# The second layer's streamed operands moved 64 bytes in their buffer

**Trace summary.** How to read it: one execution, slowest core, us unless ns; L and a number is a source line. 1 busy time by engine, 2 the same in 40 slices (tenths; PEclk the granted TensorE clock), 3 DMA queues, 4 the chain that set the end, 5 groups by cost and what they waited for, 6 DMA issues and landing times.

```text
span 2434.4 us, 40051 instructions
## 1 busy us (share of the span) xinstructions
PE 2412.9 (99%) x14608; PEld 2165.5 (89%) x14608; DVE 2277.6 (94%) x3683; ACT 1487.2 (61%) x1571; POOL 1231.8 (51%) x524
## 2 busy tenths in 40 slices
PE   8999999999999999899999999999999999999999
PEld 8999999999999999888888888888888888888887
DVE  8999999999999999899999999999999999999997
ACT  7899999999999999744444344344334334334433
POOL 0000000000000000088998898889888888888987
PEclk9999999999999999999999999999999999999999
DMA  8888888888988988887767667676666666767663
GB/s 297 313 298 302 298 300 297 301 299 300 301 300 300 300 300 302 294 289 219 229 215 216 201 216 217 199 223 213 212 208 212 216 203 215 217 199 219 210 203 104
DMA packets 259029, 605.89 MB, mean 249 GB/s; under 512 B 85264, under 2 KB 117392, under 8 KB 258832
## 3 DMA queue, kind: packets, MB, share of 16 engines
q1 hardware_dynamic: 152064, 545.33, 67.9%
q10 hardware_dynamic: 106768, 58.01, 8.5%
HBM read 578.55 MB, written 24.71 MB: 248 GB/s over the span
## 4 chain that ended last, share of the span: by engine, by line
PE 97%; ACT 1%; DVE 1%; ACTq 1%; issue 0%; DMA 0%; POOL 0%; SPq 0%; DVEq 0%
PE ps L831 38%; PE ps L775 20%; PE ps L783 19%; PE ps L837 19%; PE ps L752 1%; PE ps L744 1%; ACT hi_ring L279 1%; ACTq L384 0%; ACT inc_ring L284 0%; DMA x_group<-x_t 0%; DVE ps L642 0%; DVE inc_ring L648 0%; POOL lo_ring L267 0%; ACT h_group L307 0%; PE ps L789 0%
## 5 line engine op out<-in xcount | busy, mean ns | idle before, releaser
L267 POOL TENSOR_TENSOR lo_ring<-inc_ring,hi_ring 128x1024 fp32r<-128x1024 f32 x512 | 1230.5, 2409 | 1189.2 <-ACT hi_ring L407 1175.2
L407 ACT ACTIVATE hi_ring<-inc_ring 128x1024 fp32r<-128x1024 f32 x512 | 542.3, 1062 | 837.3 <-DVE inc_ring L648 542.9
L831 PE MATMUL ps<-hi_ring,h_high 128*128 128x512 f32 x2044 | 796.3, 390 | 9.5 <-ACT hi_ring L407 9.5
L831 PE MATMUL ps<-hi_ring,xw_and_ones 128*128 128x512 f32 x2044 | 795.9, 389 | 0.0
L648 DVE TENSOR_TENSOR inc_ring<-adj_ring,ps 128x512 f32<-128x512 f32 x1024 | 657.0, 683 | 74.3 <-POOL lo_ring L267 71.2
L480 DVE TENSOR_TENSOR lo_ring<-adj_ring,hi_ring 128x1024 fp32r<-128x1024 f32 x512 | 623.0, 1219 | 49.2 <-ACT hi_ring L279 47.8
L642 DVE SCALAR_TENSOR_TENSOR ps<-adj_ring,ps 128x512 f32<-128x512 f32 x1024 | 658.8, 689 | 8.0 <-ACT ps L380 7.6
L775 PE MATMUL ps<-xw_and_ones,hi_ring 128*128 128x258 f32 x4096 | 580.5, 284 | 0.0
L783 PE MATMUL ps<-xw_and_ones,lo_ring 128*128 128x258 f32 x4096 | 578.5, 283 | 0.0
L279 ACT ACTIVATE hi_ring<-adj_ring 128x1024 fp32r<-128x1024 f32 x512 | 537.9, 1054 | 66.3 <-PE ps L783 55.3
L837 PE MATMUL ps<-lo_ring,h_high 128*128 128x512 f32 x2044 | 546.5, 389 | 0.3 <-POOL lo_ring L267 0.3
(11 more groups left out here) (74 smaller groups left out, 322.8 us busy)
## 6 DMA issues: line engine op xcount, KB each, us to landing
adj_ring<-adj_packed SPq DMA_DIRECT2D x1024, 512.0 KB, 4.4
x_group<-x_t SPq DMA_DIRECT2D x32, 256.0 KB, 3.9
x_group<-x ACTq DMA_DIRECT2D x16, 512.0 KB, 8.9
x_scratch<-x_group ACTq DMA_DIRECT2D x16, 512.0 KB, 6.1
x_group<-x_scratch ACTq DMA_DIRECT2D x64, 128.0 KB, 6.1
hlo_scratch<-h_lo ACTq DMA_DIRECT2D x15, 512.0 KB, 5.4
out<-x_group ACTq DMA_DIRECT2D x15, 512.0 KB, 5.5
xw_and_ones<-hlo_scratch ACTq DMA_DIRECT2D x7, 1024.0 KB, 11.2
```

What stands on the lines that cost most here:

```text
L267: nc.gpsimd.tensor_tensor(lo[:, s, :], inc[:, s % INCS, :], hi[:, s, :].bitcast(F32), ALU.subtract).then_inc(lo_ready, 1)
L407: nc.scalar.activation(hi[:, b % PARTS, :], inc[:, b % INCS, :], ACT.Copy).then_inc(hi_ready, 1)
L831: mm(acc2_t(q, f), part[:, JB * b + j, at:at + P], hi[:, b % PARTS, j * GW:(j + 1) * GW], start=b == 0 and j == 0 and part is hhi, stop=Fa ...
```

**Old kernel.**

| | before |
|---|---|
| median time | 2435.69 us |
| the profiled execution | 2436.13 us, span 2434.4 us |
| granted TensorE clock, mean | 0.998 of full speed |
| TensorE matmul busy | 2412.9 us (99%) |
| VectorE busy | 2277.6 us (94%) |
| ScalarE busy | 1487.2 us (61%) |
| GpSimd busy | 1231.8 us (51%), nearly all in the second layer |
| L831, matmuls on the high part | 4088, 389 to 390 ns each by the record |
| L837, matmuls on the low part | 2044, 389 ns each |

**Task.**

```python
# x: (8192, 256), adj: (8192, 8192), weight: (256, 256), all float32
h = relu(layernorm(x))
x = x + relu(adj @ (max(sign(h), 0) @ sign(weight).T))
h = relu(layernorm(x))
mask = (adj > 0).astype(float32)
head = mask / max(sqrt(sum(mask * mask, axis=-1)), 1e-12)
inc = adj + head
x = x + (inc @ h) / sum(inc, axis=-1)
```

**Patch.** The two rings become one buffer with 64 bytes to spare. The first layer uses it as before. The second layer's views `hi2` and `lo2` begin 16 values (64 bytes) later; ScalarE writes them, GpSimd reads and writes them and TensorE streams them there. As a slot of the second layer reaches 64 bytes into the next slot of the first, the first four splits wait for one more batch of the first layer. Weights stay where they were.

```diff
--- before.py
+++ after.py
@@ -24,6 +24,7 @@
 XTS = 4
 CH = JB * P
 SQ = 32
+SHIFT = 16
 LN_EPS = 1e-5
 NORM_EPS = 1e-12
 
@@ -60,8 +61,7 @@
         hhi = sb("h_high", [P, J, D], F32R)
         xw = sb("xw_and_ones", [P, J, D + 2], F32R)
         adj = sb("adj_ring", [P, SLOTS, BATCH])
-        hi = sb("hi_ring", [P, PARTS, BATCH], F32R)
-        lo = sb("lo_ring", [P, PARTS, BATCH], F32R)
+        parts = sb("part_rings", [P, 2 * PARTS * BATCH + SHIFT], F32R)
         inc = sb("inc_ring", [P, INCS, BATCH])
         xg = sb("x_group", [P, 2, TILES, D])
         h = sb("h_group", [P, TILES, D])
@@ -87,6 +87,10 @@
         deg2 = sb("degree2", [P, TILES])
         ps = ctx.enter_context(nc.psum_tensor("ps", [P, 8, 512], F32))
 
+        hi, lo = (parts[:, k * PARTS * BATCH:(k + 1) * PARTS * BATCH].rearrange("p (s e) -> p s e", s=PARTS)
+                  for k in range(2))
+        hi2, lo2 = (parts[:, SHIFT + k * PARTS * BATCH:SHIFT + (k + 1) * PARTS * BATCH]
+                    .rearrange("p (s e) -> p s e", s=PARTS) for k in range(2))
         h_rest = xw[:].rearrange("p j e -> p (j e)")[:, 0:J * D].rearrange("p (j d) -> p j d", d=D)
         masks = inc[:, 0, :].bitcast(U8).rearrange("p (s e) -> p s e", s=MASKS)
         counts = inc[:, 1, 0:GW].bitcast(U8).rearrange("p (s e) -> p s e", s=2)
@@ -264,7 +268,7 @@
             for n in range(0, K1 // PARTS):
                 for s in range(PARTS):
                     pool.wait_ge(hi_ready, K1 + PARTS * n + s + 1)
-                    nc.gpsimd.tensor_tensor(lo[:, s, :], inc[:, s % INCS, :], hi[:, s, :].bitcast(F32),
+                    nc.gpsimd.tensor_tensor(lo2[:, s, :], inc[:, s % INCS, :], hi2[:, s, :].bitcast(F32),
                                             ALU.subtract).then_inc(lo_ready, 1)
 
         @block.scalar
@@ -403,8 +407,8 @@
             def split2(g, b):
                 k = g * NB + b
                 act.wait_ge(inc_ready, JB * (k + 1))
-                act.wait_ge(parts_free, K1 + k + 1)
-                nc.scalar.activation(hi[:, b % PARTS, :], inc[:, b % INCS, :], ACT.Copy).then_inc(hi_ready, 1)
+                act.wait_ge(parts_free, K1 + max(k + 1, min(k + 2, PARTS)))
+                nc.scalar.activation(hi2[:, b % PARTS, :], inc[:, b % INCS, :], ACT.Copy).then_inc(hi_ready, 1)
 
             def group2(g, q, first=False, norms=2):
                 c = G - 1
@@ -829,13 +833,13 @@
                         for part in (hhi, h_rest):
                             at = f * P
                             mm(acc2_t(q, f), part[:, JB * b + j, at:at + P],
-                               hi[:, b % PARTS, j * GW:(j + 1) * GW],
+                               hi2[:, b % PARTS, j * GW:(j + 1) * GW],
                                start=b == 0 and j == 0 and part is hhi, stop=False, skip_group_check=True)
                 pe.wait_ge(lo_ready, K1 + k + 1)
                 for j in range(JB):
                     for f in range(KD):
                         ins = mm(acc2_t(q, f), hhi[:, JB * b + j, f * P:(f + 1) * P],
-                                 lo[:, b % PARTS, j * GW:(j + 1) * GW], start=False, stop=False,
+                                 lo2[:, b % PARTS, j * GW:(j + 1) * GW], start=False, stop=False,
                                  skip_group_check=True)
                 ins.then_inc(parts_free, 1)
 
```

**Estimate beforehand.** The prediction took TensorE to bound the second layer; 2.3 ns saved on each of 6,144 matmuls, about 14 us, off 2435.7 gave about 2422 us, with 2406 to 2437 as the range to hold it 8 times in 10.

**Outcome.** The edit cost 0.59% of the run time.

The kernel with the change takes 2449.61 us (2448.71 to 2450.3, 5 runs) against 2435.31 us (2434.49 to 2436.21, 5 runs): 1.0059 times as long, with a 95% interval of 1.0048 to 1.007. It is slower by 14 us, where the prediction had it faster by 14.

A forecast was written before the change was run, and what follows sets the result against it.

The forecast's parts named there:

- What bounds the kernel: Second layer: TensorE bounds it, its chain of waits only matmuls without a gap, 226.7 ns for each of 512 columns.
- the others would follow: Second layer: VectorE and GpSimd can keep up, at 2.58 and 2.41 us a batch against 2.70 for TensorE.
- the later wait of the first splits costs nothing: Start of second layer: later wait of the first four splits is free, since ScalarE there waits for VectorE anyway.
- That the place of the stream acts on each matmul: Second layer: where the streamed operand begins changes each matmul's time; estimated 2.3 ns saved for each of 6,144 matmuls.
- A gain of 2.3 ns: Second layer: estimated saving for each of 6,144 matmuls from moving the streams, about 14 us in all.
- the second layer's 13.3 ns: Second layer: 226.7 ns a matmul less 213.3 for 512 columns at 2.4 GHz, ascribed to each change of weights.
- the first layer's good place: First layer, batch 4, offsets 64 and 72: 118.1 ns a matmul where 258 columns take 107.5, so 10.6 ns extra.
- carrying a time from streams of 258 columns over to streams of 512: First layer's 120.0 against 118.1 ns, 1.9 ns a matmul by stream place, used to estimate the second layer's saving.
- The rival on the slower side: Second layer: 2048-byte streams off a boundary touch one more memory stretch, 1 ns more a matmul, near 2442 us; slower: 0.10.

**Why the prediction was wrong.**

**The cause of the 14 us.** TensorE bounds the second layer without a gap, and the change raised the time from one matmul to the next there from 226.7 to 228.9 ns, at the full granted clock. Over the 6,144 matmuls of that layer its stretch grew by 13.4 us, where the whole span grew by 13.5 and the median of the runs by 14.3. What raised it is the distance in memory between the streamed operand and the weights. With streams and weights both moved by 64 bytes the kernel takes 2435.35 us, as if nothing had been changed; with the weights alone moved it takes 2475.33 us and 233.3 ns a matmul; with the streams moved by 256 bytes in the place of 64 it takes 2435.5 us. With the padding and the later waits kept but the streams put back it takes 2434.93 us, so nothing else in the change costs anything.

**What bounds the kernel: right.** That TensorE alone sets the pace of the second layer, that the others would follow and that the later wait of the first splits costs nothing held. TensorE waited 9.5 us for ScalarE ahead of the second layer in both kernels, and its first matmul there starts at 1033.65 us, after 1033.50 before. VectorE and GpSimd gained idle time (ahead of GpSimd's operation 1199 us in all, after 1189). By the code, only three splits wait longer and not four.

**That the place of the stream acts on each matmul: right, with the sign wrong.** A gain of 2.3 ns was estimated and a loss of 2.2 ns came. That the two sizes are so near is chance: the 2.3 was a value between 1.9 ns, a difference inside the first layer, and 2.7 ns, by which the second layer's 13.3 ns exceed the 10.6 of the first layer's good place, and neither measures the second layer's move.

**The step that failed: carrying a time from streams of 258 columns over to streams of 512.** The prediction took from the first layer that offsets 64 and 72 cost 1.9 ns a matmul less than offsets 0 and 8, and used that for the second layer. The first layer's fact is real, if somewhat smaller: over 14 groups the recorded starts give 120.1 and 118.5 ns, 1.6 apart. And with the second layer's streams cut to 258 columns (each matmul done twice), the 64 bytes made a matmul 1.7 ns cheaper, 118.7 against 120.4 ns, and the kernel 21 us faster, 2507.84 against 2529.01 us. At the full 512 columns the same 64 bytes make it 2.2 ns dearer. So the effect of this distance depends on the length of the stream, down to its sign. A hint lay in the trace before: nearly all single distances in the first layer scatter between 113 and 130 ns by the recorded starts, in a sequence that repeats from group to group, while those of the second layer were all 226 or 227 ns. Four matmuls in a row of one batch there, with the same stream and with weights at the same place modulo 512, took 120, 122, 124 and 123 ns to the next start. So more than the place of the two operands sets such a distance, and an average over a sequence of them need not hold at another length.

**The rival on the slower side came out in its direction.** It had a chance of 0.10, and said that a stream moved off its boundary costs each matmul 1 ns or so more and ends near 2442 us. The end was 2449.61, and its reason was wrong as well: the streams may lie off that boundary at no cost at all, if the weights lie off it with them.

**A wrong picture of the 13.3 ns.** They were called the price of a change of weights, a fixed sum. They are not fixed. Beyond the 213.3 ns that 512 columns take at 2.4 GHz, a matmul costs 13.3 ns with streams and weights in step, 15.6 with the streams 64 bytes on, and 20.0 with the weights 64 bytes on. The Trainium skill, TensorE: Matmul & The Clock Gate, section "Step-by-step: what each phase is for", says that TensorE reads streams and weights through two independent ports, so that loading the next weights takes no read bandwidth from the running matmul. Such independence does not account for the times here: one and the same pair of operands takes 226.7 or 233.3 ns a matmul by how the two lie to each other. Whether read bandwidth is what they share was not measured. The same page, "Back-to-back issue gap", gives columns at 2.4 GHz plus about 2.5 ns as the gap of a matmul by itself, an estimate of 215.8 ns at 512 columns, with no place in memory in the formula; the smallest mean at 512 columns in any run here is 226.7 ns.

**What stays open.** The runs show that the places of weights and stream count together, that 256 bytes more between them change nothing, that moving one is not the same as moving the other, and that the length of the stream turns the sign for the 64 bytes. Why it is so was not measured. That the two reads meet in the same part of the memory is a plausible reading of it, and no more. Of the distances only 0, 64 and 256 bytes and 64 the other way were run at 512 columns, so it isn't known whether any makes them cheaper than 226.7 ns.

**What to carry to other kernels.**

When TensorE runs without gaps, take the time from one matmul's start to the next, and compare it with the columns divided by the clock: what is left can hang on where streams and weights lie to each other, 6.7 ns of 233.3 here. Keep the two in step first (moving both cost nothing), and take a better distance only from a measurement at the same stream length. And when the trace of one stage is to stand for another, check that the sizes that could matter are the same, or give the sum no sign.

**What the runs showed of the hardware.**

- At 512 columns of fp32r with new weights each time, the distance between matmuls was 226.7 ns with stream and weights 0 or 256 bytes apart modulo 512, 228.9 with the stream 64 bytes on, and 233.3 with the weights 64 bytes on.
- With the streams 64 bytes on the distances are not even but repeat in threes: 225.8, 229.2, 231.7 ns. One in three is thus cheaper than any before. In the other two arrangements they are even, to the whole nanosecond of the record.
- At 258 columns the order is reversed: 120.4 ns in step, 118.7 ns with the stream 64 bytes on. In the first layer, also at 258 columns, batches with the stream 64 bytes on, in step, and 64 bytes back (modulo 256) averaged 118.5, 120.1 and 121.1 ns.
